# A two-layer decoder in one kernel: rotation partners by shuffle, maxima rows and value rows by block turns

**Profile.** The page is one execution under the profiler, slowest core; times in us unless marked ns, Lnnn a source line. Parts: engine busy times, 40 slices in busy tenths (PEclk is TensorE's granted clock), DMA queues, the critical chain, the costliest instruction groups (busy, mean ns, idle before and its releaser), DMA issues. The chain is left out here.

```text
span 2951.0 us, 51682 instructions
## 1 busy us (share of the span) xinstructions
PE 2658.3 (90%) x17628; PEld 1631.8 (55%) x17629; DVE 1945.2 (66%) x3269; ACT 1399.1 (47%) x2199; POOL 1107.2 (38%) x854
## 2 busy tenths in 40 slices
PE   7997899999868899999999999999889999857998
PEld 4775333333235556565656565656544454456997
DVE  4776777877668765657575656666546666574555
ACT  2433466666558653434343434343335555443333
POOL 3233323233036343435343434343443333063333
PEclk9998799999879999999999999999989999958999
DMA  5002222222111000000000000000043232146666
GB/s 163 0 0 63 61 59 61 58 61 58 30 58 44 1 1 1 1 1 1 1 1 1 1 1 1 1 1 1 1 113 81 74 79 69 37 138 230 219 211 195
DMA packets 102982, 160.60 MB, mean 54 GB/s; under 512 B 28349, under 2 KB 63432, under 8 KB 97160
## 3 DMA queue, kind: packets, MB, share of 16 engines
q1 hardware_dynamic: 97784, 147.88, 17.5%
q0 software_dynamic: 3408, 8.46, 0.8%
q10 hardware_dynamic: 1600, 1.61, 0.2%
HBM read 91.79 MB, written 14.96 MB: 36 GB/s over the span
## 5 line engine op out<-in xcount | busy, mean ns | idle before, releaser
L1678 DVE TENSOR_REDUCE self_nmax<-self_SM 128x2 fp32r<-128x1024 f32 x256 | 313.3, 1224 | 211.7 <-PE self_SM L1567 211.7
L1656 ACT ACTIVATE self_PT<-self_ST 128x1024 f32<-128x1024 f32 x256 | 262.9, 1027 | 329.4 <-PE self_ST L1592 329.4
L1723 POOL TENSOR_TENSOR self_U<-self_PT 128x1024 f32<-128x1024 f32 x64 | 153.9, 2405 | 613.5 <-ACT self_PT L1656 613.5
L499 DVE TENSOR_REDUCE cross_nmax<-cross_S 128x2 f32<-128x1024 f32 x256 | 310.7, 1222 | 110.2 <-PE cross_S L347 109.2
L444 ACT ACTIVATE cross_PT<-cross_S 128x1024 f32<-128x1024 f32 x256 | 260.0, 1023 | 123.3 <-PE cross_S L358 121.4
L1726 POOL TENSOR_TENSOR self_U<-self_U,self_PT 128x1024 f32<-128x1024 f32 x128 | 303.4, 2371 | 31.9 <-ACT self_PT L1656 27.0
L1602 PE MATMUL self_W<-self_PT,self_V 128*64 128x512 f32 x1024 | 237.4, 606 | 19.6 <-ACT self_PT L1656 14.6
L1146 DVE TENSOR_REDUCE cross_nmax<-cross_S 128x4 f32<-128x1024 f32 x128 | 156.5, 1223 | 133.4 <-PE cross_S L967 133.3
L1698 DVE RECIPROCAL self_rcp<-self_W 128x512 f32<-128x512 f32 x64 | 214.7, 3354 | 33.8 <-PE self_W L1609 33.1
L1083 ACT ACTIVATE cross_PT<-cross_S 128x1024 f32<-128x1024 f32 x128 | 131.0, 1024 | 127.6 <-PE cross_S L983 127.4
L1602 PEld LDWEIGHTS self_W<-self_PT,self_V 128*64 128x64 f32 x1024 | 72.5, 139 | 161.4 <-issue 123.2
(11 more groups left out here) (450 smaller groups left out, 7002.8 us busy)
## 6 DMA issues: line engine op xcount, KB each, us to landing
moe_staged<-in_L_ffn_W SPq DMA_DIRECT2D x36, 1024.0 KB, 6.1
cross_ks<-cross_parts SPq DMA_DIRECT2D x384, 64.0 KB, 2.3
cross_qs<-cross_parts SPq DMA_DIRECT2D x376, 64.0 KB, 2.3
all_x<-in_L_ffn_W SPq DMA_DIRECT2D x14, 1024.0 KB
all_x<-sorted_rows SPq DMA_DIRECT2D x83, 130.0 KB, 2.1
cross_cT<-in_ctx_T SPq DMA_DIRECT2D x16, 512.0 KB, 4.6
sorted_rows<-all_spare_row SPq DMA_DIRECT2D x1, 5460.0 KB, 23.8
all_x<-in_x SPq DMA_DIRECT2D x8, 512.0 KB, 4.0
```

The source lines that it names most:

```text
L499: dve.tensor_reduce(nmax[:, g % 2, 0:R, n % PER_G], S[:, slot[st], :, :], AX.X, ALU.max, negate=True).then_inc(s_maxed, 1)
L1656: act.activation(PT[:, k, :, :], ST[:, :, :], ACT.Exp).then_inc(exped.sem, 1)
L1678: dve.tensor_reduce(nmax[:, i, 0:P:D], SM[:, :, :], AX.X, ALU.max, negate=True).then_inc(maxed.sem, 1)
L1723: pool.tensor_tensor(U[:, c % 2, :, :], PT[:, 0, :, :], PT[:, 1, :, :], ALU.add).then_inc(added.sem, 1)
```

**Timings so far.**

| what | value |
|---|---|
| median of 3 runs | 2952.5 us |
| the profiled execution's own time | 2952.82 us |
| its span in the profile | 2951.0 us |
| TensorE busy in the span | 2658.3 us (90%) |
| VectorE busy | 1945.2 us (66%) |
| ScalarE busy | 1399.1 us (47%) |
| GpSimd busy | 1107.2 us (38%) |
| 300 to 700 us (in cross attention 0): TensorE, VectorE, ScalarE | 382.74, 314.48, 250.02 us |
| 1300 to 1900 us (in self attention): TensorE, VectorE, ScalarE | 559.95, 377.85, 247.47 us |
| 2250 to 2400 us (in cross attention 1): TensorE, VectorE, ScalarE | 150.00, 96.28, 79.15 us |
| granted TensorE clock in these three | 0.96, 0.99, 1.00 of full speed |

**Reference program.**

```python
# cross attention 0: the pair (2i, 2i+1) is rotated; cross attention 1: the pair (i, i + 8)
q, k = _rotate(q, sin_q, cos_q), _rotate(k, sin_k, cos_k)      # x1*cos - x2*sin, x1*sin + x2*cos
att = einsum('bhqd,bhkd->bhqk', q, k) / sqrt(D)
y = softmax(att) @ v
# self attention, D = 64
y = softmax(q @ k.T / sqrt(64)) @ v
x = x + y.reshape(B, T, H * 64) @ W_out
```

**Patch.** In both cross attentions `rot` leaves TensorE. The weights' columns of cross attention 0 are put in another order on the host, so that both stages have a channel's partner 16 partitions away in a block of 32; VectorE shuffles the row (`stream_shuffle`) and then multiplies by the sine. The places of nearly all steps in the tables are new.

In self attention the maxima are written to an array of 128x32, which VectorE turns in blocks of 32; four transfers on the sync queue put them into a row in one of two buffers. `ma` and `mb` are gone on TensorE and ScalarE. The sums are turned in blocks, so that each is needed once and the reciprocal is over 128x16; the value product is turned by VectorE out of the accumulator (ScalarE copied it before), multiplied by the reciprocal and turned back. The value product waits for each exponential by itself. The list of steps becomes a table of times, with an order of its own for VectorE.

```diff
@@ cross attentions (both the same way) @@
-    RINGED = ("norm", "qk", "rot", "v", "out", "mt")
+    RINGED = ("norm", "qk", "v", "out", "mt")
-                elif kind == "rot":
-                    dst = free_bank(st)
-                    pe.wait_ge(s_act, nth_act[("qk", b, n, KC - 1)])
...
-                    pe.matmul(dst, turnm[:, :], rows[:, n % 2, :], start=True, stop=True).then_inc(s_full, 1)
...
+        PARTNER = [p ^ 16 for p in range(32)]
-                    dve.wait_ge(s_full, nth_full[st])
+                    dve.wait_ge(s_act, nth_act[("qk", b, n, KC - 1)])
...
-                    dve.tensor_tensor(rsin[:, n % 2, :], src, sin[:, :], ALU.mult).then_inc(s_dve, 1)
+                    dve.stream_shuffle(rsin[:, n % 2, :], rows[:, n % 2, :], PARTNER).then_inc(s_shuffled, 1)
+                    dve.wait_ge(s_shuffled, nth_rot[st])
+                    dve.tensor_tensor(rsin[:, n % 2, :], rsin[:, n % 2, :], sin[:, :], ALU.mult).then_inc(s_dve, 1)
...
-                        pool.wait_ge(s_dve, nth_dve[("rot", b, n)])
+                        pool.wait_ge(s_shuffled, nth_rot[("rot", b, n)])
@@ self attention: the plan @@
+    LATER = {"max": 0.00, "rows": -0.70, "av": 1.30, "scale": -1.10}
...
+            for k, t in enumerate((0.00, 1.90, 4.00, 6.40)):
+                add(o + t, "exact", c * NT + k, NC * NT)
+            add(o + 8.10, "av", c, NC)
...
+            for i, t in enumerate((-15.00, -11.30, -9.70, -8.10)):
+                at_chunk(c, o + t, "max", c * NT + i, NC * NT)
+            at_chunk(c, o - 5.70, "rows", c, NC)
+            at_chunk(c, o - 19.60, "half", c, NC)
+            at_chunk(c, o - 17.60, "q", c, NC)
...
@@ self attention: TensorE @@
-                elif kind == "ma":
-                    halves = [free_bank(pe, b, order, (which, n, rel)) for which in ("ma", "mb")]
-                    reach(pe, maxed, "max", b, order, ("max", n * NT + NT - 1, rel))
...
                     if k == 0:
                         reach(pe, drained["dve"], "dve", b, order, ("k", c, rel))
-                        reach(pe, drained["act"], "act", b, order, ("mb", c, rel))
+                        rows_in(pe, b, order, c, rel)
...
-                        m = pe.matmul(ST[:, j, :], ones_r[at, :], mrow[at, :], start=False, stop=True)
+                        m = pe.matmul(ST[:, j, :], ones_r[at, :], mrow[at, c % 2, :], start=False, stop=True)
...
                 elif kind == "av":
-                    exped.wait(pe, b, NT * (n + 1))
...
                     for k in range(NT):
+                        exped.wait(pe, b, NT * n + k + 1)
@@ self attention: ScalarE @@
-                elif kind in ("ma", "mb"):
...
-                elif kind == "av":
...
-                    act.copy(Oraw[:, n % 2, :], bank_of(order, st)).then_inc(lifted.sem, 1)
@@ self attention: VectorE and the sync queue @@
-                    dve.tensor_reduce(nmax[:, i, 0:P:D], SM[:, :, :], AX.X, ALU.max, negate=True).then_inc(maxed.sem, 1)
+                    if i == 0:
+                        turned_max.wait(dve, b, n_rows)
+                    dve.tensor_reduce(nmax[:, i:2 * NT:NT], SM[:, :, :], AX.X, ALU.max, negate=True).then_inc(maxed.sem, 1)
+                elif kind == "rows":
+                    maxed.wait(dve, b, n_max)
+                    rowed.wait(dve, b, MROWS * n_rows)
+                    n_rows += 1
+                    dve.transpose(nmax_T[:, :].bitcast(F32), nmax[:, :].bitcast(F32)).then_inc(turned_max.sem, 1)
...
-                    dve.reciprocal(rcp[:, :], bank_of(order, st)).then_inc(done, 1)
+                    dve.transpose(turned[:, :, :].rearrange("p c x -> p (c x)"), bank_of(order, st)).then_inc(done, 1)
+                    reach(dve, drained["dve"], "dve", b, order, st)
+                    dve.reciprocal(rcp[:, :], turned[:, :, 0]).then_inc(inverted.sem, 1)
+                elif kind == "av":
+                    valued.wait(dve, b, n + 1)
+                    weighed.wait(dve, b, n - 1)
+                    dve.transpose(turned_av[:, n % 2, :, :].rearrange("p c x -> p (c x)"), bank_of(order, st)).then_inc(lifted.sem, 1)
                 elif kind == "scale":
...
-                    dve.tensor_tensor(OT[:, n, :], Oraw[:, n % 2, :], rcp[:, :], ALU.mult).then_inc(scaled.sem, 1)
+                    dve.tensor_tensor(turned[:, :, :], turned_av[:, n % 2, :, :], rcp[:, :].unsqueeze(2).to_broadcast([P, NB, BLOCK]),
+                                      ALU.mult).then_inc(weighed.sem, 1)
+                    weighed.wait(dve, b, n + 1)
+                    dve.transpose(OT[:, n, :], turned[:, :, :].rearrange("p c x -> p (c x)")).then_inc(scaled.sem, 1)
...
+        def sync_steps(sp, b, order):
+            for kind, n, rel in order.steps:
+                if kind == "rows":
+                    turned_max.wait(sp, b, order.nth["rows"][(kind, n, rel)])
+                    to = mrow[:, n % 2, :].bitcast(F32).rearrange("p (i a y) -> p i a y", i=NT, y=32)
+                    for a in range(P // 32):
+                        sp.dma_start(to[0:P:D, :, a, :], nmax_T[32 * a:32 * a + 2 * NT, :].bitcast(F32)).then_inc(rowed.sem, 16)
```

More of the change, by code:

```diff
@@ L114, in spread_attention @@
         o = UNITS * b
-        at[("ctx", b, 0)] = o - 50.0
+        at[("ctx", b, 0)] = o - 52.90
         for i in range(NT):
-            at[("stat", b, i)] = o - 47.4 + i
-        at[("root", b, 0)] = o - 42.0
-        at[("htok", b, 0)] = o - 40.0
+            at[("stat", b, i)] = o - 51.50 + i
+        at[("root", b, 0)] = o - 45.90
+        at[("htok", b, 0)] = o - 39.90
         for c in range(KC):
-            at[("norm", b, c)] = o - 38.0 + c
-        for n, t in zip(QK_ORDER, (-44.0, -36.0, -28.0, -20.0)):
+            at[("norm", b, c)] = o - 38.20 + c
@@ L123, in spread_attention @@
+        for n, t in zip(QK_ORDER, (-43.70, -35.40, -27.80, -20.00)):
             for part in range(KC):
[L124 to L127, removed]
+                at[("qk", b, n, part)] = o + t + part + 0.40
+            at[("rot", b, n)] = o + t + 1.80
+            at[("rope", b, n)] = o + t + 0.50
+            at[("high", b, n)] = o + t + 7.20
@@ L128, in spread_attention @@
         for g in range(GROUPS):
[L129 removed]
+            free = o + PER_G * g - 22.00
             for s4 in range(4):
[L131 to L133 removed]
+                at[("stack", b, g, s4)] = free + 0.80 * s4
+            at[("mt", b, g)] = o + PER_G * g - 4.80
+            at[("mdma", b, g)] = o + PER_G * g - 4.50
             for k in range(NT):
[L135 removed]
+                at[("value", b, g, k)] = o + PER_G * (g + 1) + k - 0.50
@@ L154, in spread_attention @@
     for c in range(KC):
-        start[("norm", 0, c)] = -30.9 + 0.1 * c
+        start[("norm", 0, c)] = -31.15 + 0.1 * c
     for i in range(NT):
-        start[("stat", 0, i)] = -40.0 + i
-        start[("stat", 1, i)] = -31.2 + 0.05 * i
-    for n, t in ((1, -30.0), (0, -29.8), (3, -28.8), (2, -28.0)):
+        start[("stat", 0, i)] = -39.95 + i
+        start[("stat", 1, i)] = -31.50 + 0.05 * i
+    for n, t in ((1, -30.00), (0, -29.82), (3, -28.40), (2, -27.73)):
         for part in range(KC):
-            start[("qk", 0, n, part)] = t + 0.1 * part
@@ L162, in spread_attention @@
-    for m, t in enumerate((-29.2, -28.5)):
+            start[("qk", 0, n, part)] = t + 0.10 * part
+    for m, t in enumerate((-29.45, -28.35)):
         for part in range(2):
-            start[("v", 0, m, part)] = t + 0.1 * part
+            start[("v", 0, m, part)] = t + 0.12 * part
     at.update(start)
@@ L227, in spread_attention @@
     nth_dve = counted([st for st in dve_steps if st[0] in dve_kinds])
+    nth_rot = counted([st for st in dve_steps if st[0] == "rot"])
     nth_high = counted([st for st in act_steps if st[0] == "high"])
@@ L624, in sp_program @@
             sp.dma_start(cT[:, 0, :, :], ctx_d[0].rearrange("(k p) t -> p k t", p=P)).then_inc(s_ctx[0], 16)
-            for t, d in zip((turnm, sin, cos), rope[::-1]):
+            for t, d in zip((sin, cos), rope[::-1]):
                 sp.dma_start(t[:, :], d).then_inc(s_rot, 16)
@@ L710, in window_attention @@
     at = {}
-    at[("wide", 0, 0)] = -7.5
-    at[("fix", 0, 0)] = -2.5
+    at[("wide", 0, 0)] = -7.90
+    at[("fix", 0, 0)] = -3.40
     for b in range(B):
         o = UNITS * b
-        at[("ctx", b, 0)] = o - 36.0
+        at[("ctx", b, 0)] = o - 32.10
         for i in range(NT):
[L717 to L722, removed]
-            for part in range(KC):
[L724 to L728, removed]
+            at[("stat", b, i)] = o - 36.50 + i
+        at[("root", b, 0)] = o - 30.70
+        at[("htok", b, 0)] = o - 29.00
+        at[("norm", b, 0)] = o - 24.30
+        at[("norm", b, 1)] = o - 21.90
+        for n, t in zip(QK_ORDER, (-23.80, -20.00, -17.00, -10.80)):
+            for part in range(KC):
+                at[("qk", b, n, part)] = o + t + part + 0.50
+            at[("rot", b, n)] = o + t + 3.20
+            at[("rope", b, n)] = o + t + 2.40
```

(158 more changed lines are left out.)

140 lines of the change are left out of this document (64 added, 76 removed).

**Outcome.** Change in run time: -4.7%.

The changed kernel takes 2814.82 us (median of 4 runs, 2812.32 to 2821.11) against 2952.87 us for the kernel before (the three runs given above and one more): a ratio of 0.9534, 95% interval 0.9516 to 0.9552.

| stretch | before, us | after, us | difference |
|---|---|---|---|
| start to the end of cross attention 0 | 820.5 | 769.1 | -51.4 |
| from there to self attention's first exact product (FFN) | 214.3 | 214.9 | +0.6 |
| self attention, first to last exact product | 1088.9 | 1020.8 | -68.1 |
| from there to the end of cross attention 1 | 449.7 | 427.9 | -21.8 |
| rest (mixture of experts) | 377.6 | 377.8 | +0.2 |

The account below looks back on a forecast made before the run. The prediction took TensorE to set the pace of all three touched stages. From 2952.5 us it subtracted 110 for self attention and 44 for both cross attentions (22 each), giving about 2800 us, range 2735 to 2865.

Parts of the forecast that it names:

- TensorE sets the pace: All three touched stages: TensorE is the limiting engine, in self attention busy for 560 of 600 us mid-stage.
- The row matmuls, 0.55 us a chunk, 35 us in all: Self attention: the eight small matmuls turning the maxima into a row leave TensorE, saving 0.55 us in each of 64 chunks.
- The sum no longer waits 0.69 us for a bank, 44 us in all: Self attention: with two of eight bank uses a chunk gone, the sum behind the row matmuls stops waiting 0.69 us.
- The reciprocal blocks reductions, and the value product waits for all exponentials: about 30 us: Self attention: shorter reciprocal and waiting for one exponential at a time remove about 30 of 42 us idle time.
- VectorE stays near 10 us a chunk and under TensorE: Self attention: VectorE gets three 704 ns block turns for 2.65 us less reciprocal, staying near 10 us a chunk.
- The transfers' landing is hidden: Self attention: four transfers of the maxima are issued about half a chunk before use, so their landing costs nothing.
- The strongest way to the other side: Self attention: maxima rows 3 us late in 64 chunks would lose 190 us, about 2990 us; slower given 0.05.
- 25 us a cross attention from the rotation matmuls, 3 given back to VectorE: Each cross attention: 32 rotation matmuls leave TensorE, counted 25 us, a little given back to VectorE's shuffle; 22 us net.
- VectorE's share: Cross attentions: the shuffle adds 22 us a stage to VectorE, busy 314 of 400 us before, bringing it near 90%.

**Why the prediction was right, and where its steps were not.**

The forecast was 2800 us, 2735 to 2865, and 2814.82 us was measured. That the total came so near was luck, because its errors offset each other: self attention was put at 110 us and gave 68.1, the two cross attentions at 22 us each and gave 51.4 and 21.8.

**The main cause.** The gain has two parts. In self attention TensorE no longer runs the matmuls that turned the maxima into a row, nor stands behind them for a bank that VectorE frees only after a 3.36 us reciprocal. With the new order and both old operations put back the kernel took 2896.03 us, 81 more than the changed one; its stage took 1101.4 us and TensorE waited 44.1 us for that reciprocal. With the rows moved to transfers and the long reciprocal kept, the stage took 1017.3 us, the changed kernel's 1020.8 within the spread. Against the kernel before, whose wait for that reciprocal was 14.3 us, the new operations in the old order gave 53.9 of the 68.1 us and the new order the rest. In the cross attentions the gain comes from taking the rotation matmuls off TensorE together with new places for the steps: with the shuffle at the old places the kernel took 2879.82 us instead of 2814.82, so 65 us were lost, where these two stages had gained 73; with the new places and the rotation still by matmul it took 2919.32 us, some 34 us less than before the change.

**TensorE sets the pace.** Right in self attention, where it was busy for 93% of the stage's middle: 28.7 us of work given back to it cost 30.2 us, and 62 us given back to VectorE cost nothing. In the cross attentions it was too simple, as 29 us less work on TensorE shortened cross attention 0 by only 6.4 us.

**The row matmuls, 0.55 us a chunk, 35 us in all.** The mechanism held and the size nearly: with those matmuls put back alone, the kernel took 2846.89 us, 32 us more, of which 28.7 us were TensorE's busy time. The stage's busy time fell by only 19 us in all, since the new order has some 10 us more of it than the old (993.5 against 984.0 us with the same operations).

**The sum no longer waits 0.69 us for a bank, 44 us in all.** This was the mis-sized term. One chunk of the timeline was multiplied by 64, but over the whole stage of the kernel before, that wait came 21 times and made 9.1 us. It did go to zero.

**The reciprocal blocks reductions, and the value product waits for all exponentials: about 30 us.** The value product's idle time, 19.5 us in the stage, went to zero as expected; no run undid its waiting for one exponential at a time, so that this is the cause is not shown. The reductions' part failed: the wait of the rough scores for them was 21.4 us before and 18.9 after, and with the reciprocal of 128x512 and ScalarE's copy put back alone the kernel took 2811.64 us, no slower. What the long reciprocal held up was not the reductions but the row matmuls, through their banks, 14.3 us of waiting in the kernel before that the forecast's sum did not have: in the new order, with the row matmuls back as well, it cost 49 us (2896.03 against 2846.89). The two remedies overlap; once the rows go by transfers, the block turns buy nothing.

**VectorE stays near 10 us a chunk and under TensorE.** Right: 634 us busy in the stage, over its 64 chunks 9.9 us each, where the kernel before had 10.9. A slip on the way changed nothing: the reciprocal shrinks by 3.10 us (3354 to 254 ns) and not by 2.65.

**The transfers' landing is hidden.** Right in the changed order, where the turn starts 6.7 us ahead of the use, less than the half chunk of 8.2 us that was forecast, and TensorE never waits for the transfers. The strongest way to the other side was these rows coming late: it happened, small, only with the old list of steps, where TensorE waited 14.5 us for them and the kernel took 2835.2 us.

**25 us a cross attention from the rotation matmuls, 3 given back to VectorE.** This step failed in its mechanism. Their work did leave TensorE (29 us less busy in cross attention 0 with the shuffle at the old places), but 24 us came back as idle time, above all before the score matmuls, whose wait for the exponential grew from 9.7 to 34.8 us. The forecast took work removed from the busiest engine as time saved; for matmuls that stand between two waits it wasn't. VectorE's share came out as forecast, 89% of the stretch from 300 to 700 us and 86% of the stage.

**The new places weren't priced at all.** In cross attention 0 they alone gave 33.8 us, with waits for the maxima rows' transfers of 5.8 us gone to 0.8 and the waits for the exponential from 9.7 to 2.8. In cross attention 1 neither the places alone nor the operation alone gained anything (6.4 and 4.8 us more, where that stage varies by 6 us between kernels with the same steps); only both together gave 21.8. The forecast of 22 us for that stage met the number and not the reason. Which of the many moved steps carries it was not tried.

**Cost of the VectorE operations.** The trace has the reciprocal at 3354 ns for 512 elements a partition, read from the accumulators, and at 254 ns for 16 in SBUF, so about 6.25 ns for each further element, where a block turn takes 704 ns for all 512, 1.4 ns each. The Trainium skill, VectorE: DVE Perf Modes, section "First, the fixed hardware budget", says that the reciprocal runs as an iterative divide with a repeat count of 8; the trace agrees in that an element costs several times what it costs in a block turn. The small reciprocal shortens VectorE's time, and as the kernel with the long one put back shows (2811.64 us), that was not the time that counted.

**What to carry to other kernels.**

Here, removing work from the busiest engine shortened a stage only where no wait next to it took its place: before counting it, look at what the engine waited for just before and after the removed instructions, and plan to move their neighbours. Don't multiply a wait seen once in the timeline; the waits view has its total over the stage. When two edits cure the same wait, one can look decisive without the other and worthless with it (here the block turns, 49 us or none), so undo them one by one and both together.

**What the runs showed of the hardware.**

GpSimd's cosine multiplication became slower, though only what it waits for changed. It took 1282 ns (median) in cross attention 0 before and 1725 ns after; the addition behind it stayed at 1279. The timeline of the changed kernel shows what runs beside it:

```profile
473.18 0.69 DVE L530 TENSOR_TENSOR cross_rsin<-cross_rsin,cross_sin 128x512 f32<-128x512 f32 x1
473.29 1.73 POOL L599 TENSOR_TENSOR cross_rows<-cross_rows,cross_cos 128x512 f32<-128x512 f32 x1 [3.54 <-DVE cross_rsin L528]
475.10 1.29 POOL L602 TENSOR_TENSOR cross_rows<-cross_rows,cross_rsin 128x512 f32<-128x512 f32 x1
```

It now starts together with VectorE's sine multiplication, which since the change reads two SBUF tensors (one came from the accumulators before), and overlaps it for 0.58 us. The Trainium skill, GPSIMD Engine Reference, section "1. Specifications", says that GpSimd shares its SBUF interfaces with VectorE and contends with instructions of two SBUF inputs. The trace agrees, with 0.44 us lost. The changed kernel also has one cosine multiplication without the overlap, though VectorE's reduction out of the accumulators runs beside it, and one with half of it:

```profile
293.13 1.26 POOL L599 TENSOR_TENSOR cross_rows<-cross_rows,cross_cos 128x512 f32<-128x512 f32 x1
...
2285.67 0.69 DVE L1182 TENSOR_TENSOR cross_rsin<-cross_rsin,cross_sin 128x512 f32<-128x512 f32 x1
2286.08 1.42 POOL L1252 TENSOR_TENSOR cross_rows<-cross_rows,cross_cos 128x512 f32<-128x512 f32 x1 [9.97 <-DVE cross_rsin L1180]
```

The first took 1.26 us; the second, overlapped for 0.28 us, lost 0.15. With the rotation still by matmul the same multiplication took 1283 ns (median) throughout. So the loss grows with the overlap and is 0.13 to 0.14 us smaller than it. Where GpSimd started first, at 275.93 us, it kept its 1.27 us, and VectorE's sine multiplication, overlapped for its first 0.49 us, took 1.04 us in place of 0.69. GpSimd is busy for a third of that stage, and no wait of TensorE for it is recorded there.
